# Warm-up matmuls from a tile of ones, single ones among the first steps, eight-column modulation products, and a new order of three engines

**Profiler page.** The page is one execution under the profiler, slowest core; times in us unless marked ns, Lnnn a source line. Parts: engine busy times, 40 slices in busy tenths (PEclk is TensorE's granted clock), DMA queues, the critical chain, the costliest instruction groups (busy, mean ns, idle before and its releaser), DMA issues.

```text
span 111.7 us, 1924 instructions; the slowest of 8 cores (110.0 to 111.7 us)
## 1 busy us (share of the span) xinstructions
PE 105.8 (95%) x691; PEld 100.0 (90%) x691; DVE 84.0 (75%) x197; ACT 57.8 (52%) x107; POOL 10.8 (10%) x36
## 2 busy tenths in 40 slices
PE   4979999999999999999999999999999999999990
PEld 4956858899988999999999999999999999999980
DVE  5373999999999999999999969999958503423301
ACT  5150488899899829974766534745544023000000
POOL 6001070001005000006300000200100000000000
PEclk9999999999999999999999999999999999999999
DMA  3898988999500500694000450000000130002311
GB/s 91 99 283 134 233 238 287 338 290 348 205 3 0 147 0 0 209 360 182 0 6 0 188 188 0 3 6 0 0 0 0 45 148 0 0 0 116 119 70 70
DMA packets 5496, 12.30 MB, mean 110 GB/s; under 512 B 592, under 2 KB 2896, under 8 KB 5488
## 3 DMA queue, kind: packets, MB, share of 16 engines
q1 hardware_dynamic: 5488, 12.19, 35.8%
HBM read 10.09 MB, written 2.10 MB: 109 GB/s over the span
## 4 chain that ended last, share of the span: by engine, by line
PE 77%; DVE 11%; DMA 5%; issue 3%; SPq 1%; DVEq 0%
PE f2B L1322 15%; PE f1B L1322 15%; PE f0B L1322 12%; PE yB L1293 8%; DMA X<-early 5%; PE qrB L1266 5%; PE h0B L1192 3%; PE qrB L1258 3%; PE tB L1306 3%; PE h0B L1293 2%; PE h1B L1293 2%; PE yB L1279 2%; DVE R L880 2%; DVE R L881 1%; PE h0B L1212 1%
## 5 line engine op out<-in xcount | busy, mean ns | idle before, releaser
L1322 PE MATMUL f2B<-WT,YT 128*128 128x384 f32 x96 | 18.5, 340 | 0.0
L1322 PE MATMUL f1B<-WT,YT 128*128 128x384 f32 x96 | 18.3, 339 | 0.0
L1322 PEld LDWEIGHTS f1B<-WT,YT 128*128 128x128 f32 x96 | 16.5, 188 | 0.0
L1322 PEld LDWEIGHTS f2B<-WT,YT 128*128 128x128 f32 x96 | 16.5, 188 | 0.0
L1322 PE MATMUL f0B<-WT,YT 128*128 128x292 f32 x96 | 14.2, 298 | 0.0
L1322 PEld LDWEIGHTS f0B<-WT,YT 128*128 128x128 f32 x96 | 13.5, 189 | 0.0
L899 DVE SCALAR_TENSOR_TENSOR Y<-yB,d_all,mid 128x510 f32<-128x510 f32 x8 | 6.0, 745 | 5.5 <-ACT mid L553 4.6
L1293 PE MATMUL yB<-G,RR 128*128 128x256 f32 x72 | 9.6, 282 | 0.0
L567 ACT ACTIVATE zT<-tB 96x128 fp32r<-96x128 f32 x4 | 1.1, 270 | 16.4 <-PE tB L1329 16.4
L1293 PEld LDWEIGHTS yB<-G,RR 128*128 128x128 f32 x72 | 9.0, 189 | 0.0
L408 POOL COPY Y<-y_fix 128x2 f32<-128x2 f32 x8 | 3.8, 489 | 39.7 <-PE tB L1306 30.4
(11 more groups left out here) (179 smaller groups left out, 204.7 us busy)
## 6 DMA issues: line engine op xcount, KB each, us to landing
rows<-x SPq DMA_DIRECT2D x4, 512.0 KB, 6.4
X<-early SPq DMA_DIRECT2D x3, 512.0 KB, 6.9
rows<-ffn_w SPq DMA_DIRECT2D x2, 768.0 KB, 13.1
stage<-ffn_w SPq DMA_DIRECT2D x2, 768.0 KB, 10.7
out<-rows SPq DMA_DIRECT2D x3, 512.0 KB, 2.7
stage<-ffn_w SPq DMA_DIRECT2D x2, 584.0 KB, 9.8
X<-early SPq DMA_DIRECT2D x2, 256.0 KB, 5.3
stage<-lora_b SPq DMA_DIRECT2D x1, 384.0 KB, 3.4
```

Source lines behind the costliest of these rows:

```text
L1322: mm = pe.matmul(fB[r][:, 0:n], YT[:, j % 2, w, c, :], WT[:, m, c, n0:n0 + n], start=(k == 0), stop=(k == FP - 1))
```

**Old kernel.**

| | us |
|---|---|
| median of 3 runs | 113.28 (112.08 to 113.65) |
| profiled execution | 113.49 |
| its span, slowest core (core 3) | 111.7 |
| spans of the 8 cores | 110.0 to 111.7 |

**Computes.**

```python
# x (64, 64, 1024), cond (64, 128); weights (4, 64, 64, 3), mod_w (4, 64, 128)
def _layer(x, style, w, b, mw, mb, typ):
    s = style @ mw.T + mb                                   # modulation
    weight = SCALE * w * s[:, None, :, None]
    demod = lax.rsqrt(jnp.sum(weight * weight, axis=(2, 3)) + EPS)
    weight = weight * demod[:, :, None, None]
    ...                                                     # convolution, 'same' / 'upsample' + blur / 'same' / blur + 'downsample'
out = x
for i, typ in enumerate(('same', 'upsample', 'same', 'downsample')):
    out = _layer(out, style, weights[i], biases[i], mod_w[i], mod_b[i], typ)
# feed-forward: one product of 1024x1024, and the rank-8 product of the expert with the highest logit
logits = x_flat @ gate_w.T + expert_bias
base_out = jnp.einsum('bth,oh->bto', x, W_up)
z = jnp.einsum('nh,erh->ner', x_flat, lora_A)
d = jnp.einsum('ner,ehr->neh', z, lora_B) * SCALE
delta = jnp.einsum('neh,ne->nh', d, one_hot(argmax(logits)))
x = x + base_out + delta                                    # base_out + delta of the four layers' output
```

**Patch.** The fillers read a tile of ones that VectorE sets first, so they no longer wait for GpSimd's `ident`, and write another PSUM bank. Five still stand ahead of the first modulation; the three after `demod` go, and ten single ones (`fill`) stand among the steps up to the first `turn_y`. The products of `modulations` have 8 moving columns where they had 128; `first_modulation` stays. The lists of ScalarE, VectorE and TensorE are put in another order, with the same calls otherwise.

```diff
+            nc.vector.memset(filler[:], 1.0).then_inc(filler_ready, 1)
             nc.vector.memset(warm[:], 1.0).then_inc(warm_ready, 1)
...
-                    pe.matmul(yB[:, 0:P], ident[:], ident[:], start=True, stop=True)
+                    pe.matmul(fB[2][:, 0:P], filler[:], filler[:], start=True, stop=True)
+
+            def fill():
+                pe.matmul(fB[2][:, 0:P], filler[:], filler[:], start=True, stop=True)
...
-                        mm = pe.matmul(sP[half:half + C, i, :], modwT[:, i, :], wide_cond, start=True, stop=True)
+                        mm = pe.matmul(sP[half:half + C, i, 0:B], modwT[:, i, :], condT, start=True, stop=True)
...
-            pe.wait_ge(ident_ready, 1)
+            pe.wait_ge(filler_ready, 1)
             keep_busy(5)
             first_modulation()
+            fill()
+            fill()
             modulations()
+            fill()
             conv_h0(0)
             demod()
-            keep_busy(3)
             conv_h0(1)
+            fill()
             edge_h()
             make_q0()
+            fill()
+            fill()
+            fill()
             edge_u()
             make_r0()
+            edge_v()
             conv_h(1, 0)
-            edge_v()
+            fill()
             make_q(1)
+            fill()
             edge_y()
             conv_y0(0)
             make_r(1)
+            fill()
             turn_y(0, 0)
             conv_y0(1)
+            make_q(2)
             conv_h(1, 1)
             turn_y(0, 1)
-            make_q(2)
             conv_y(1, 0)
             ffn(0, 0, 0, 6)
             ffn(0, 0, 6, 12)
-            ffn(0, 0, 12, 18)
-            ffn(0, 0, 18, 24)
+            make_r(2)
             ffn(0, 1, 0, 6)
-            turn_y(1, 0)
+            ffn(0, 2, 0, 6)
             ffn(0, 1, 6, 12)
             ffn(0, 1, 12, 18)
+            ffn(0, 2, 6, 12)
+            ffn(0, 0, 12, 18)
+            turn_y(1, 0)
+            conv_h_sum(2, 0)
...
```

VectorE's list at the start (the first lines, the rest is permuted in the same way, as is ScalarE's):

```diff
+            h_table_sum()
             first_scale()
-            h_table_sum()
             h_table_lo()
             all_scales()
             later_scales()
             square_scales()
+            scale_e2()
             edge_biases()
+            t_tap_sums()
             sum_weights()
-            t_tap_sums()
+            y_tap_sums()
             variance()
-            scale_e2()
             t_taps()
             demod_roots()
             scale_e3()
-            y_tap_sums()
-            y_taps()
             scale_b0()
+            r_tap_sums()
             scale_e1()
-            r_tap_sums()
             edge_h()
-            edge_h_scale()
             r_taps()
             edge_h_columns()
+            edge_h_scale()
+            qr_table_lo()
+            edge_u_scale()
+            scale_t(1, 0)
+            edge_u_bias()
+            scale_t(1, 1)
+            edge_u_outermost()
+            y_taps()
             split_x(1, 0)
+            r_odd_from_psum(0, 0)
...
```

More of the change, by code:

```diff
@@ L101, in adaln_ffn_kernel @@
         warm = sb("warm", [P, 1])
+        filler = sb("filler", [P, P])
         stat = sb("stat", [P, 2, BLOCKS, C], F32R)
@@ L185, in adaln_ffn_kernel @@
         out_stored = [sem(f"out_stored{p}") for p in range(2)]
-        pool_zeros, dve_zeros, warm_ready, ident_ready = sems("pool_zeros dve_zeros warm_ready ident_ready")
+        pool_zeros, dve_zeros, warm_ready, ident_ready, filler_ready = sems("pool_zeros dve_zeros warm_ready ident_ready filler_ready")
         s_psum, s0_ready, s_all_ready, s_sq_ready, s23_ready = sems("s_psum s0_ready s_all_ready s_sq_ready s23_ready")
@@ L585, in _ @@
             edge_taps()
-            h_from_psum(0, 0)
-            split_x(1, 0)
+            qr_table_hi()
             q_scale0(0)
-            h_columns(0, 0)
             q_scale0(1)
-            qr_table_hi()
             scale_t(1, 0)
             scale_t(1, 1)
+            split_x(1, 0)
+            h_from_psum(0, 0)
             split_x(1, 1)
             r_from_psum(0, 0)
+            h_columns(0, 0)
             r_from_psum(0, 1)
+            h_from_psum(0, 1)
             ffn_hi(0, 0)
-            h_from_psum(0, 1)
+            h_columns(0, 1)
@@ L599, in _ @@
             q_split(1, 0)
-            ffn_hi(0, 1)
             q_split(1, 1)
             h_from_psum(1, 0)
+            h_columns(1, 0)
             scale_t(2, 0)
-            h_columns(0, 1)
-            h_columns(1, 0)
+            scale_t(2, 1)
             y_from_psum(0, 0)
-            scale_t(2, 1)
-            ffn_hi(1, 0)
[L609 to L618, removed]
+            h_split(1, 0)
+            ffn_hi(0, 1)
+            r_from_psum(1, 0)
+            yt_out(0, 0)
+            r_from_psum(1, 1)
+            y_from_psum(0, 1)
+            r_split(1, 0)
+            ffn_hi(1, 0)
             q_split(2, 0)
             q_split(2, 1)
+            yt_out(0, 1)
+            ffn_hi(2, 0)
+            h_from_psum(1, 1)
+            scale_t(3, 0)
+            y_from_psum(1, 0)
@@ L621, in _ @@
+            ffn_hi(1, 1)
+            split_x(2, 0)
             h_columns(1, 1)
-            y_from_psum(1, 0)
             scale_t(3, 1)
+            ffn_hi(2, 1)
             h_split(1, 1)
             r_split(1, 1)
-            split_x(2, 0)
             split_x(2, 1)
-            ffn_hi(2, 0)
-            ffn_hi(2, 1)
+            h_sum_out(2, 0)
             yt_out(1, 0)
+            r_from_psum(2, 0)
             y_from_psum(1, 1)
-            r_from_psum(2, 0)
             lora_hi()
-            h_sum_out(2, 0)
+            r_from_psum(2, 1)
@@ L635, in _ @@
+            h_sum_out(2, 1)
             z_out(0)
-            h_sum_out(2, 1)
-            r_from_psum(2, 1)
             yt_out(1, 1)
             q_split(3, 0)
+            h_columns(2, 0)
             q_split(3, 1)
+            split_x(3, 0)
+            h_columns(2, 1)
             r_split(2, 0)
-            h_columns(2, 0)
             h_split(2, 0)
-            split_x(3, 0)
-            r_from_psum(3, 0)
             r_split(2, 1)
-            h_columns(2, 1)
             y_from_psum(2, 0)
+            split_x(3, 1)
@@ L649, in _ @@
             h_sum_out(3, 0)
             h_split(2, 1)
+            r_from_psum(3, 0)
             yt_out(2, 0)
-            split_x(3, 1)
             h_columns(3, 0)
+            r_from_psum(3, 1)
             y_from_psum(2, 1)
             r_split(3, 0)
+            z_out(1)
+            h_split(3, 0)
             h_sum_out(3, 1)
-            h_split(3, 0)
-            z_out(1)
             yt_out(2, 1)
             h_columns(3, 1)
-            r_from_psum(3, 1)
-            y_from_psum(3, 0)
@@ L663, in _ @@
             h_split(3, 1)
             r_split(3, 1)
+            y_from_psum(3, 0)
             yt_out(3, 0)
+            y_from_psum(3, 1)
             z_out(2)
-            y_from_psum(3, 1)
             yt_out(3, 1)
@@ L995, in _ @@
             scale_e3()
-            y_tap_sums()
-            y_taps()
             scale_b0()
+            r_tap_sums()
             scale_e1()
-            r_tap_sums()
             edge_h()
-            edge_h_scale()
             r_taps()
             edge_h_columns()
-            split_x(1, 0)
-            h_differences(0, 0)
[L1007 to L1017, removed]
+            edge_h_scale()
[6 more added lines that the diff above has]
+            y_taps()
+            split_x(1, 0)
+            r_odd_from_psum(0, 0)
+            edge_v_scale()
+            r_odd_from_psum(0, 1)
+            edge_v_bias()
@@ L1018, in _ @@
+            r_sums(0, 0)
+            split_x(1, 1)
+            h_differences(0, 0)
+            edge_y_scale()
+            h_differences(0, 1)
+            edge_y_bias()
+            q_split(1, 0)
+            q_split(1, 1)
+            ffn_lo(0, 0)
+            h_differences(1, 0)
+            scale_t(2, 0)
             r_sums(0, 1)
-            ffn_lo(0, 0)
+            y_from_psum(0, 0)
             ffn_lo(0, 2)
-            split_x(1, 1)
-            edge_y_scale()
-            q_split(1, 0)
@@ L1024, in _ @@
[L1024 to L1029, removed]
             r_odd_from_psum(1, 0)
-            r_odd_from_psum(1, 1)
-            yt_out(0, 0)
             ffn_lo(0, 4)
             r_sums(1, 0)
+            r_odd_from_psum(1, 1)
             scale_t(2, 1)
+            yt_out(0, 0)
             y_from_psum(0, 1)
+            r_split(1, 0)
             h_split(1, 0)
-            r_split(1, 0)
+            ffn_lo(1, 0)
@@ L1039, in _ @@
+            q_split(2, 0)
+            yt_out(0, 1)
+            q_split(2, 1)
             ffn_lo(0, 6)
-            yt_out(0, 1)
-            ffn_lo(1, 0)
+            ffn_lo(1, 2)
             r_sums(1, 1)
+            ffn_lo(2, 0)
             x_differences(2, 0)
-            q_split(2, 0)
-            ffn_lo(1, 2)
+            ffn_lo(2, 2)
+            ffn_lo(1, 4)
+            h_differences(1, 1)
+            split_x(2, 0)
             x_differences(2, 1)
+            ffn_lo(1, 6)
             y_from_psum(1, 0)
```

(106 more changed lines are left out.)

**After the run.** New time over old: 1.0142, so slower.

| | before | after |
|---|---|---|
| median of 14 runs, us | 113.43 | 114.14 |
| lowest of them, us | 112.03 | 113.74 |
| profiled execution, us | 113.49 | 113.89 |
| its spans by core, us | 110.0 to 111.7 | 109.6 to 112.0 |

The kernel after is slower, by under 2%: ratio 1.0142, 95% interval 1.0106 to 1.0177. That ratio is larger than the one of the two medians (114.14 / 113.43 = 1.006) because it leaves out executions that stand 1.5% above the fastest of their kernel or have one die late at a lower clock, and these are one in 14 of the kernel after, but on the chips of the experiments 24 in 50 of the kernel before. Four of the 14 times of before lie between 112.03 and 112.60; none of after lies under 113.74.

A forecast was written before the change was run, and what follows sets the result against it. The prediction took TensorE on the slowest core to set the end, running almost without a gap from make_q(1). Its terms, -1.0 - 0.3 + 0.5 = -0.8 us, gave 112.5 us, with a range of 111.0 to 113.8.

The forecast's parts named there:

- The fillers bring the slowest core 1.0 us: Start, through conv_h0(0): earlier, more frequent fillers raise TensorE's clock; up to 1.8 us gained on the slowest core, 1.0 counted.
- the idle time that the prediction feared: Ahead of conv_h0(0): fillers still leave TensorE idle until the modulation weights land, one reason for counting 1.0 of 1.8 us.
- The strongest way to the other side: Start: light modulation products leave the clock low through conv_h0(0) and conv_h0(1) on some core, 1.9 us more; time 115.3 us.
- The fillers behind make_q(1) cost 0.5 us: Behind make_q(1): two fillers stand in TensorE's full stretch, about 0.3 us for one, and cost 0.5 us together.
- VectorE's new order gains 0.3 us: Ahead of make_q(1): y_tap_sums moves into the wait for demod and R leaves PSUM sooner, about 0.3 us gained.
- the later reordering 0: Later lists: the reordering swaps full work for full work, 0 us.
- The wait ahead of `make_q(1)` meant to go: Just ahead of make_q(1): TensorE's wait of 0.25 us goes, within the about 0.3 us from VectorE's order.
- almost without a gap from make_q(1), so what starts it earlier comes off the end: From make_q(1) to the end: TensorE takes 89.6 and 89.7 us on two cores, so an earlier make_q(1) shortens the time.

**Why the prediction was wrong: the clock came up later on more cores, and VectorE, not TensorE, set the pace after the start.**

The prediction was 112.5 us, a gain of 0.8; measured were 114.14 against 113.43 us, ratio 1.0142.

**The main cause.** The change gains at the start and gives more back. On the slowest core of the profile `make_q(1)`, the step behind the start, begins 0.5 us earlier, and in the mean of the cores the rest takes 0.75 us longer (90.43 against 89.68 us). The rest is longer above all because of the order of the lists up to the first Y stage: put alone into the kernel before, it moved `conv_y(1, 0)` from 12.89 to 13.72 us behind `make_q(1)`. And no execution is left in which all cores start quickly: of 13 executions of the kernel after, each had a core that took 111.9 us or more, while of 14 of the kernel before four ended in 112.03 to 112.60 us, under every time of the kernel after. That comes from the eight-column modulation products. With 128 columns again, and nothing else changed, the kernel after took 113.57 us, and all eight cores in its profile ran `conv_h0(0)` in 1.9 to 2.0 us. On the same chip the kernel after with its eight-column products, only without two late fillers and with `make_q(2)` back in its old place, took 114.15 us.

**"The fillers bring the slowest core 1.0 us" was the step that failed first.** Together with 0.3 us from VectorE's order it had `make_q(1)` start 1.3 us earlier on the slowest core. It started 0.5 us earlier, 0.43 of it because `conv_h0(0)` ended at 10.37 us instead of 10.80, and still mostly at the lower clock. That the cores differ by TensorE's clock during `conv_h0(0)`, and that the slowest core sets the time, was right. Which way the change moves the clock was not. The eight instructions of `conv_h0(0)` take 634 ns each (the median) on a late core and 377 on a quick one, level 1.2 against 2.4 GHz, and the change put four cores of eight in the late group in place of two. Five fillers, the modulation products and three single fillers kept TensorE at work without a wait up to `conv_h0(0)` at 6.8 us on the slowest core, so the idle time that the prediction feared was not there. The width of the products was what mattered: in the kernel before, eight columns alone, nothing else changed, made seven of eight cores take 3.75 to 3.78 us in the profile, and over ten executions late cores (a span of 111.35 us or more) with a mean clock above 0.99 were 26 of 80, against 2 of 152 beside them. The prediction had named this as a doubt and priced it by shrinking a gain from 1.8 to 1.0 instead of asking how often one of eight cores would miss. On the quick cores the start did come 1.0 us earlier (the mean of `make_q(1)` is 19.6 us on the four quick cores after, 20.7 on the six before), but the time is that of the slowest.

The Trainium skill, "TensorE: Matmul & The Clock Gate", section "What's actually happening", says that the low clock is the default and that activity releases it, at a point which is not tied to the kernel's start. The traces agree: with one program, the first two single fillers took 0.71 us on one core and 1.23 on another.

**The strongest way to the other side, that the light products leave the clock low, went the right way, in part.** It was given a time of 115.3 us, though its own terms (113.28, 1.9 and 0.5) add up to 115.7. The clock was low through `conv_h0(0)` on more cores, but `conv_h0(1)`, which it also counted, ran quickly: it took 2.00 us on the slowest core.

**The change did help in one thing that the prediction did not see.** In the 48 executions of the kernel before that ran beside the experiments, 61 of 384 cores had a mean granted clock of 0.99 or less, and 60 of them were late. The trace of one such core was read, in the kernel before with other later lists: the clock fell after the light edge steps, and `make_r0` took 4.00 us instead of 2.40. After the change it was 2 of 104 cores. Three parts had that effect by themselves: 0 of 80 cores with the new order, 0 of 80 with the new fillers and products, 1 of 80 with the eight-column products and nothing else, which leave the edge steps as they were. (The later lists alone still had 7 of 80.) And another core of the execution whose trace was read had an equally light stretch, TensorE busy for 0.88 of 2 us, and no fall. So what brings the fall isn't shown. But cores late with a clock above 0.99 went from 28 of 384 to 51 of 104. The change traded one late core for another kind.

**"The fillers behind make_q(1) cost 0.5 us": the right size for the old order, but not additive.** In the old order all new fillers and narrow products cost 0.40 us behind `make_q(1)` (90.08 against 89.68). In the new order they cost 0.14 (90.43 against 90.29), and to take the two late ones out, with `make_q(2)` put back, gave nothing (90.46): TensorE waited for VectorE in their place.

**"VectorE's new order gains 0.3 us, the later reordering 0": wrong in sign.** The new order as a whole costs 0.61 us behind `make_q(1)` (90.29 against 89.68). The early lists alone cost 1.32 us (91.00), the later ones alone gain 0.13 (89.55); so "0" was near for the later lists behind the old early ones, but behind the new early lists they win 0.7 us back. Why isn't shown.

The prediction moved `y_tap_sums` into VectorE's wait for `demod`. That wait is there on the slowest core of the kernel before, and not on a quick one. `variance`, the step that takes the result of `demod`, on core 3 and then on core 5:

```profile
11.23 0.19 DVE L747 TENSOR_SCALAR var<-f0B 128x32 f32<-128x32 f32 x1 [1.93 <-PE f0B L1146]
8.97 0.19 DVE L747 TENSOR_SCALAR var<-f0B 128x32 f32<-128x32 f32 x1
```

On the quick cores the work put ahead of `variance` delays it, and `demod` itself waits 0.43 to 0.44 us for VectorE in the kernel after. Behind that, in the old order VectorE did the X split and the H difference for the next stages while TensorE did the edge steps. The new order puts this work behind the edge steps, so VectorE first waits 0.9, 0.3 and 0.4 us for their three products and must do it later: between 12 and 34 us it was busy for 19.9 to 20.4 us on every core of the kernel after and of the new order without the fillers, for 21.1 to 21.6 on every core of the kernel before. With `conv_h0(0)` at 6.6 us and equally fast, the new order with old fillers and products reaches the second piece of Y 0.98 us later, on its core 0 against core 5 of the kernel before:

```profile
31.77 0.74 DVE L899 SCALAR_TENSOR_TENSOR Y<-yB,d_all,mid 128x510 f32<-128x510 f32 x1
30.79 0.74 DVE L899 SCALAR_TENSOR_TENSOR Y<-yB,d_all,mid 128x510 f32<-128x510 f32 x1
```

The wait ahead of `make_q(1)` meant to go stayed, 0.20 us instead of 0.25. That it is VectorE's list and not those of the other two engines rests on these waits; no run changed it alone.

**The premise "almost without a gap from make_q(1), so what starts it earlier comes off the end"** held within one kernel: the sum is 89.6 to 89.8 us on all eight cores of before. It is a fact of that order of work, not of TensorE alone. Both engines were nearly full there, VectorE at nine tenths from 11 to 64 us, and in the new order TensorE waited for it.

**What stays open.** How much of the 0.7 us between the medians belongs to each part isn't settled by the times, which differ between chips (113.43, 113.88 and 113.89 us for the same kernel before). The kernel after itself was not timed beside the experiments, and the two runs with only the early or only the later lists are one execution each.

**What to carry to other kernels.**

Where a program on eight cores is timed by its slowest, judge work at the start by how often one core misses the upper clock, from all cores and many executions, not from a median core. Before trimming matmuls that seem wasted ahead of the first full product, read that product's duration on all cores: here 120 unused columns in each of eight matmuls were the difference between 1.9 to 2.0 us on eight cores and up to 3.55 us on four. Where two engines are full side by side, don't move one engine's ready work behind a wait: here it came back as waits of TensorE of 0.7 to 0.8 us several steps later, which moved to another step when the step that waited was moved.

**What the runs showed of the hardware.**

The granted clock in the profile read 1.00 on cores whose matmuls ran at half rate before the first rise (on core 3 of the kernel before the eight instructions of `conv_h0(0)` took 3.78 us, the equal eight of `conv_h0(1)` 1.89), but it did show a later fall: 0.70 and 0.50 between 16 and 20 us, 0.985 in the mean of that core. For the start only the durations of equal instructions tell the level in these traces. The fall came after a stretch in which TensorE was busy for 0.88 of 2 us; on another core of the same execution the same 0.88 of 2 us was followed by no fall.
